# Soft mixture: the slots' bias in the place of phi's first row, instead of bias matmuls

## The diff under test

GpSimd subtracts phi's first row, loaded into every partition (1 MB), from all of phi in eight pieces during the third attention, one piece in each of its units 16 to 23. SyncE then loads the slots' bias into the place of the first row. ScalarE, when it keeps a turned tile for the mixture, sets the first feature to 1 (scale 0 and bias 1 in partition 0), which takes two operations per tile instead of one. The bias matmuls and the making of the bf16 parts are gone.

```diff
@@ -174,6 +175,11 @@
         a = self.nc.scalar
         bank = self.banks[self.turn_bank["ln", s, b]]
         a.wait_ge(*self.of_tile(self.xn_turned, s, b))
+        if s == Soft.s:
+            a.activation(self.xnT[:, 0, b * P:(b + 1) * P], bank[:, 0:P], ACT.Identity, scale=self.not_first,
+                         bias=self.ident[:, 0:1]).then_inc(*self.astep.up())
+            a.activation(self.xnT[:, 1, b * P:(b + 1) * P], bank[:, P:2 * P], ACT.Copy).then_inc(*self.xnT_ready[s % 2].up())
+            return
         a.activation(self.xnT[:, :, b * P:(b + 1) * P], bank[:, 0:KD * P].rearrange("p (k t) -> p k t", k=KD),
                      ACT.Copy).then_inc(*self.xnT_ready[s % 2].up())
...
@@ -210,7 +216,8 @@
         for i in range(2):
             v.tensor_reduce(c.par[:, i:i + 1], halves[:, i, :], AX.X, ALU.add).then_inc(*c.consts.up())
         v.tensor_reduce(c.sixteens, c.ident.rearrange("p (c i r) -> p i c r", c=2, i=4), AX.XY, ALU.add).then_inc(*c.consts.up())
-        v.wait_ge(*c.consts.at(13))
+        v.tensor_scalar(c.not_first, c.ident[:, 0:1], -1.0, 1.0, ALU.mult, ALU.add).then_inc(*c.consts.up())
+        v.wait_ge(*c.consts.at(14))
         v.wait_ge(*c.gates_set.at(1))
     def pe(self):
...
@@ -643,8 +650,6 @@
                 c.ln_apply(self.s + 1, u // 2 - 3)
             for k in self.tail_steps(u):
                 self.tail.tail_dve(k, self.group, B)
-            if u == 12:
-                self.ahead.ahead_dve()
             if u < units:
                 self.dve_max(u)
             if 2 <= u <= units + 1 and u % 2 == 1:
...
@@ -719,6 +724,7 @@
                 c.ln_power(self.s + 1, b)
             for x in self.behind[u]:
                 self.pool_project(x)
+            self.ahead.ahead_pool(u)
...
@@ -1564,36 +1567,11 @@
             self.c.ln_keep(self.s + 1, k - 2)
-class BiasParts:
-
-
-    def __init__(self, c):
-        self.c = c
-        c.limit = SBUF_END
-        self.y, self.part = c.high("slot_bias", [ST, P]), c.high("slot_bias_parts", [ST, 3, P], BF16)
-        self.dram = c.dram("phi_b_parts", [3, SLOTS], BF16)
-        self.loaded, self.split, self.stored = (c.named("slot_bias_loaded", 16), c.named("slot_bias_split"),
-                                                c.named("slot_bias_stored", 16))
-
-    def dve(self):
-        v, c = self.c.nc.vector, self.c
-        v.wait_ge(*self.loaded.at(1))
-        for n in range(3):
-            v.tensor_copy(self.part[:, n, :], self.y).then_inc(*(self.split if n == 2 else c.vstep).up())
-            if n < 2:
-                v.wait_ge(*c.vstep.now())
-                v.tensor_tensor(self.y, self.y, self.part[:, n, :], ALU.subtract).then_inc(*c.vstep.up())
-                v.wait_ge(*c.vstep.now())
-
-    def sp(self):
-        c, q = self.c, self.c.nc.sync
-        q.dma_start(self.y, c.d["phi_b"].rearrange("a (s p) -> (a s) p", p=P)).then_inc(*self.loaded.up())
-        q.wait_ge(*self.split.at(1))
-        q.dma_start(self.dram.rearrange("n (s p) -> s n p", p=P), self.part).then_inc(*self.stored.up())
-        q.wait_ge(*self.stored.at(1))
-
-
 class Soft:
+
+
+
+
...
@@ -1604,22 +1582,29 @@
         self.c = c
         c.limit = SBUF_END
         self.phi, self.phi_at = c.high("phiT", [P, KD, SLOTS]), c.limit
-        self.phib = c.high("phi_b_parts", [3, SLOTS], BF16)
+        self.phi_first = c.high("phi_first_row", [P, SLOTS])
         self.low = c.limit
-        self.phi_loaded = c.named("phi_loaded", 16)
-
-    def ahead_dve(self):
-        pass
+        self.phi_loaded, self.bias_row_loaded = c.named("phi_loaded", 16), c.named("slot_bias_loaded", 16)
+        self.phi_less_first = c.named("phi_less_first_row")
     def ahead_sp(self):
         q = self.c.nc.sync
-        q.dma_start(self.phib, self.c.bias_parts.dram).then_inc(*self.phi_loaded.up())
+        q.dma_start(self.phi_first, self.c.d["phiT"][0:1, 0, :].to_broadcast([P, SLOTS])).then_inc(*self.phi_loaded.up())
         q.dma_start(self.phi, self.c.d["phiT"]).then_inc(*self.phi_loaded.up())
+
+    def ahead_pool(self, u):
+
+        g, n = self.c.nc.gpsimd, u - 16
+        if n == 0:
+            g.wait_ge(*self.phi_loaded.at(2))
+        if 0 <= n < 8:
+            part, cs = self.phi[:, n // 4, n % 4 * 512:(n % 4 + 1) * 512], slice(n % 4 * 512, (n % 4 + 1) * 512)
+            g.tensor_tensor(part, part, self.phi_first[:, cs], ALU.subtract).then_inc(*self.phi_less_first.up())
     def begin(self, front):
         c, sig, self.front = self.c, self.c.named, front
         self.group, self.nd, self.ne, self.nl, self.nc = 4, 8, 7, 3, 3
-        c.at, c.limit = c.floor, self.low
+        c.at, c.limit = c.floor, self.phi_at
         t = c.tmp
         self.acc = t("slot_sums", [P, ST, D])
         disp_at = c.at
...
@@ -1672,8 +1657,8 @@
         c.take(j)
         cs = slice(j * 512, (j + 1) * 512)
         for k in range(KD):
-            t.matmul(c.banks[j], c.xnT[:, k, b * P:(b + 1) * P], self.phi[:, k, cs], start=k == 0, stop=False)
-        t.matmul(c.banks[j], c.onesb[0:3, 0:P], self.phib[:, cs], start=False, stop=True).then_inc(*self.logits_made.up())
+            mm = t.matmul(c.banks[j], c.xnT[:, k, b * P:(b + 1) * P], self.phi[:, k, cs], start=k == 0, stop=k == KD - 1)
+        mm.then_inc(*self.logits_made.up())
     def pe_less_max(self, b, j):
...
@@ -1754,7 +1739,8 @@
     def pe(self):
         c, t, half = self.c, self.c.nc.tensor, ST // 2
-        t.wait_ge(*self.phi_loaded.at(2))
+        t.wait_ge(*self.phi_less_first.at(8))
+        t.wait_ge(*self.bias_row_loaded.at(1))
         self.pe_tile(0, [])
         for b in range(B):
             if b + 1 < B:
...
@@ -2002,6 +1988,8 @@
     def sp(self):
         c, q = self.c, self.c.nc.sync
+        q.wait_ge(*self.phi_less_first.at(8))
+        q.dma_start(self.phi[0:1, 0, :], c.d["phi_b"]).then_inc(*self.bias_row_loaded.up())
         q.wait_ge(*self.front.o_projected.at(B))
         self.sp_load_expert(0)
         for b in range(B):
```

More of the change, by code:

```diff
@@ L70, in __init__ @@
         self.sixteens = self.sb("sixteen_of_64", [P, 4])
+        self.not_first = self.sb("all_but_first", [P, 1])
         self.gates = self.sb("gates", [P, 8])
@@ L222, in act @@
         a.activation(c.gates, c.gates, ACT.Tanh).then_inc(*c.gates_set.up())
-        a.wait_ge(*c.consts.at(13))
+        a.wait_ge(*c.consts.at(14))
     def load_x(self, b):
@@ L1115, in __init__ @@
         self.router_loaded, self.shared_loaded = c.named("router_loaded", 16), c.named("shared_loaded", 16)
-    def ahead_dve(self):
-        if self.layer == 0:
-            self.c.bias_parts.dve()
+    def ahead_pool(self, u):
+        pass
     def ahead_sp(self):
         c, q = self.c, self.c.nc.sync
-        if self.layer == 0:
-            c.bias_parts.sp()
         q.dma_start(self.router, c.d[f"L{self.layer}_router"]).then_inc(*self.router_loaded.up())
@@ L2486, in program @@
     emit(begin)
-    c.bias_parts = BiasParts(c)
     moe0 = Moe(c, 0, E0, I0, 1)
```

## The program it belongs to

```python
def _layernorm(x, axis=-1, eps=1e-05):
    m = jnp.mean(x, axis=axis, keepdims=True)
    v = jnp.var(x, axis=axis, keepdims=True)
    return (x - m) / jnp.sqrt(v + eps)
...
    logits = (jnp.einsum('tzd,ed->tze', x, phi_w) + phi_b).reshape(t, z, n, p)
    D = jax.nn.softmax(logits, axis=3)
    C = jax.nn.softmax(logits, axis=2)
    X_tilde = jnp.einsum('tznp,tzd->npd', D, x)
    X_tilde = jnp.clip(X_tilde, -33000.0, 65000.0)
    ...                                   # normalized over d, tanh
    Y_tilde = jnp.einsum('npd,ndH->npH', X_tilde, expert_w) + expert_b[:, None, :]
    Y = jnp.einsum('tznp,npH->tzH', C, Y_tilde)
...
x = x + jnp.tanh(g_xattn[2]) * _L2_xattn_ref(_layernorm(x, axis=-1), ...)
x = x + jnp.tanh(g_ffn[2]) * _L2_ffn_ref(_layernorm(x, axis=-1), ...)
```

## Where the time went without the edit

| | us |
|---|---|
| time, median of 3 | 2406.59 |
| the profiled execution's own time | 2405.36 |
| its span | 2404.1 |
| TensorE matmul busy | 2151.6 (89%) |
| VectorE busy | 1211.3 (50%) |
| ScalarE busy | 732.3 (30%) |
| GpSimd busy | 510.1 (21%) |

### One profiled run, no edit

How to read it: one execution, slowest core, us unless ns; L and a number is a source line. 1 busy time by engine, 2 the same in 40 slices (tenths; PEclk the granted TensorE clock), 3 DMA queues, 4 the chain that set the end, 5 groups by cost and what they waited for, 6 DMA issues and landing times.

```text
span 2404.1 us, 39357 instructions
## 1 busy us (share of the span) xinstructions
PE 2151.6 (89%) x15753; PEld 1559.8 (65%) x15753; DVE 1211.3 (50%) x2673; ACT 732.3 (30%) x1465; POOL 510.1 (21%) x737
## 2 busy tenths in 40 slices
PE   6898799878996999996798799998999999998887
PEld 3455688634555999993355255576876777775587
DVE  3564122244453222225466977767752554555487
ACT  3432111133311111112342333322224344332553
POOL 2321200164331400006321322320000000000265
PEclk9997899989996999997799999998999999998889
DMA  2002777411003449972100111186300000000000
GB/s 93 2 1 79 276 286 286 152 36 38 12 10 143 148 149 332 336 266 59 48 1 19 52 71 53 71 299 244 105 36 1 1 1 1 1 19 1 1 17 21
DMA packets 63996, 226.36 MB, mean 94 GB/s; under 512 B 13876, under 2 KB 38980, under 8 KB 48840
## 3 DMA queue, kind: packets, MB, share of 16 engines
q1 hardware_dynamic: 59208, 211.27, 24.6%
q0 software_dynamic: 4608, 12.59, 1.6%
HBM read 182.40 MB, written 41.43 MB: 93 GB/s over the span
## 4 chain that ended last, share of the span: by engine, by line
PE 80%; DVE 9%; POOL 4%; issue 4%; ACT 3%; DMA 1%; SPq 0%; DVEq 0%; POOLq 0%; ACTq 0%
PE bank L1217 14%; PE bank L1231 7%; PE bank L848 5%; PE bank L1786 5%; PE bank L1728 5%; PE bank L1675 4%; PE bank L472 4%; PE bank L449 4%; PE bank L405 3%; PE bank L137 3%; PE bank L906 3%; PE bank L916 3%; PE bank L841 2%; PE bank L440 2%; PE bank L445 2%
## 5 line engine op out<-in xcount | busy, mean ns | idle before, releaser
L1217 PE MATMUL bank<-block_T,expert_w 128*128 128x128 f32 (+1 forms) x2352 | 280.1, 278 | 1.6 <-issue 1.6
L1217 PEld LDWEIGHTS bank<-block_T,expert_w 128*128 128x128 f32 (+1 forms) x2352 | 271.5, 189 | 14.1 <-issue 9.3
L1395 DVE TENSOR_TENSOR hidden<-silu,bank 128x256 f32<-128x256 f32 x202 | 78.8, 390 | 292.9 <-ACT silu L1285 292.9
L154 POOL TENSOR_SCALAR ln_var_eps<-ln_mean_var 128x1 f32<-128x1 f32 x128 | 31.6, 247 | 873.2 <-DVE ln_mean_var L149 872.8
L1285 ACT ACTIVATE silu<-bank 128x256 f32<-128x256 f32 x202 | 72.5, 359 | 416.8 <-PE bank L1217 416.8
L540 ACT ACTIVATE probsT<-bank 128x512 f32<-128x512 f32 x192 | 104.2, 594 | 311.0 <-PE bank L449 310.7
L182 DVE SCALAR_TENSOR_TENSOR x_residual<-bank,gates,x_residual 128x256 f32<-128x256 f32 x80 | 38.7, 484 | 266.3 <-PE bank L483 144.2
L588 DVE TENSOR_REDUCE row_max<-bank 128x4 bf16<-128x512 f32 x192 | 123.1, 683 | 73.4 <-PE bank L427 72.8
L1468 POOL DMA_INDIRECT gathered<-sorted_y,pos_int x48 | 48.8, 1017 | 491.1 <-DMA sorted_y<-block_out 479.5
L137 PE MATMUL bank<-identity,x_normed 128*128 128x128 f32 x256 | 57.1, 311 | 100.8 <-DVE x_normed L162 91.0
L1231 PE MATMUL bank<-expert_w,hidden 128*128 128x256 f32 (+1 forms) x588 | 141.6, 383 | 0.0
(11 more groups left out here) (281 smaller groups left out, 4150.2 us busy)
## 6 DMA issues: line engine op xcount, KB each, us to landing
expert_w<-in_L_experts SPq DMA_DIRECT2D x39, 1536.0 KB, 8.9
expert_w<-in_L_experts SPq DMA_DIRECT2D x23, 2176.0 KB, 8.7
combine_exp_rows<-slot_logits SPq DMA_DIRECT2D x16, 1024.0 KB, 3.8
expert_w<-in_expert_w SPq DMA_DIRECT2D x11, 1024.0 KB, 7.7
dispatch<-combine_exp_rows SPq DMA_DIRECT2D x10, 1024.0 KB, 4.8
block_rows<-sorted_x SPq DMA_DIRECT2D x62, 128.0 KB, 8.6
sorted_y<-block_out SPq DMA_DIRECT2D x62, 128.0 KB, 8.8
slot_logits<-combine_exp_rows SPq DMA_DIRECT2D x6, 1024.0 KB, 4.8
```

What stands on the lines that cost most here:

```text
L1217: mm = t.matmul(c.banks[o][0:m, at:at + P], w[:, col:col + m], x_in[:, k, :], start=k == 0, stop=k == KD - 1)
```

## Timing with the edit

Faster: a run takes 0.62% less time than it did.

The changed kernel takes 2390.9 us (2389.98 to 2392.36), against 2406.11 us (2404.64 to 2407.0) for the kernel before in the same comparison: ratio 0.9938, 95% interval 0.9925 to 0.9951, 15.2 us less.

The account below looks back on a forecast made before the run. TensorE was taken to bound most of the mixture's first half, VectorE its four tiles from 1330 to 1390 us. Sum: 2406.6 - 15 (eleven tiles) - 1 (four) - 1.3 (first) - 0.3 (bias parts) + 1.5 (added work) = 2390.5 us, range 2386 to 2396.

Parts of the forecast that it names:

- The eleven tiles at TensorE's limit: Mixture's first half, about 1390 to 1571 us: four bias matmuls fewer per tile save 1.28 to 1.5 us, together 14 to 16.
- VectorE's room: Same eleven tiles: VectorE, waiting 1.46 us for last logits and 2.11 for sums, can follow about 1.4 us.
- The four tiles at VectorE's limit: Mixture from 1330 to 1390 us: VectorE is the limit with GpSimd beside it, so perhaps 1 us gain together.
- a rival of 20 us: GpSimd's subtractions hold VectorE and the first four tiles' clock stays low: over 20 us together, 2412 us; chance of slower 0.02.
- The first tile: Mixture's first tile, with nothing to overlap: gives back its 1.3 us.
- The added work: GpSimd's eight subtractions in the third attention, ScalarE's second operation per tile, bias row transfer: 1.5 us charged for all.
- The bias parts in the first attention: First attention: leaving out the bias parts gives 0.3 us.
- the last tile's end: Mixture's last tile: no separate term; ScalarE's about 0.2 us more is on the path only there, within the charge.

## Afterwards

### Why the prediction was right, and which of its terms were off

The forecast was 2390.5 us (2386 to 2396), and the changed kernel takes 2390.9 us. The main cause is the one that was named: 64 small bias matmuls leave TensorE in the mixture's first half, where TensorE set the pace for eleven of sixteen tiles. With these matmuls alone left out of the old kernel it takes 2392.2 us against 2405.1 us, and its tiles there have the same 15.25 us as after the whole change, down from 16.51.

- **The eleven tiles at TensorE's limit: 14 to 16 us forecast, from four matmuls of 0.32 us in each tile and little more; 13.8 us measured** (180.88 to 167.07 us). The mechanism was right, but the parts were not the forecast ones. Taking the matmuls out frees TensorE by 16.51 - 14.64 = 1.87 us per tile and not by 1.28 to 1.5: 4 x 0.32 us for the matmuls, 0.39 us because three float32 groups in a row take 5.15 instead of 5.54 us, and 0.20 us because the two subtractions of maxima no longer stand right behind a bias matmul (0.22 instead of 0.32 us each). Only 1.26 us of it became time. With the bias left out in two of four banks the tile already fell by 1.03 us, to 15.48.
- **VectorE's room: 1.4 us forecast, 1.26 us measured.** The forecast took VectorE to follow until its wait for a tile's last logits (1.46 us) was used up. What closed was another path, a ring through both engines: slot sums from TensorE, then VectorE's two dispatch products and the maxima of bank 1 (the second 512 slots), then TensorE's subtraction of them, which stands ahead of the next sums in TensorE's order. After the change TensorE waits 0.45 us per tile there. When VectorE takes those maxima ahead of the second product the wait is gone, the tile falls to TensorE's own 14.64 us and the kernel to 2384.9 us.
- **The four tiles at VectorE's limit: 1 us gain forecast, 2 us loss measured** (59.12 to 61.11 us). These are the tiles behind the first, and this step failed. With less work between its waits TensorE was granted less of its clock, 0.84 instead of 0.89 from 1326 to 1387 us. A group of four float32 matmul records behind the wait of 4.7 us then took 3.62 us, at half the clock, so at 1.2 instead of 2.4 GHz, and VectorE waited 0.35 to 0.78 us in each tile for the logits, 2.27 us together instead of 0.53. With the waits filled by unused matmuls, and nothing else changed, the clock was 0.97, no such wait was left, the four tiles took 58.42 us and the kernel 2388.2 us. Some 0.3 of the 2 us is another thing, one dispatch product of 4.47 instead of 4.18 us beside GpSimd. With only the bias matmuls left out of the old kernel the four tiles took 60.98 us, so the loss is not one of the added work. The forecast named this risk only as part of a rival of 20 us; it is real, and it costs about 2 us against the kernel before and 2.7 us against a filled wait. On the two levels the Trainium skill, "TensorE: Matmul & The Clock Gate", Part 1 ("The HAM clock gate"), says that the default state is throttled and activity releases it, with 1.2 and 2.4 GHz as the two states. The trace agrees: a group takes 1.88 us or, when it lies wholly in a slow stretch (granted clock 0.50 from 1352.4 to 1355.8 us), 3.62 us, and in the groups of 3.2 us the clock rose on the way (0.57 from 1337.1 to 1340.1 us).
- **The first tile: 1.3 us forecast, 1.75 us measured**, by the same undercounting of what a bias matmul costs its neighbours.
- **The added work: 1.5 us charged, nothing measured.** From 1003 us to the first logits the two kernels take 313.72 and 313.69 us. GpSimd's subtractions took 1.26 us each (1.1 us was forecast), and in the window from 1230 to 1290 us VectorE's residual updates idled 17.3 instead of 15.3 us, 10.3 of it for GpSimd; but TensorE was busy for 55.85 us of that window in both kernels and waited there for ScalarE alone. With only the bias matmuls left out, and so without the added work, the stretch from near 1003 us to the first logits took 313.59 us. The Trainium skill, "SBUF — State Buffer", "Who interferes with whom", says that a VectorE instruction with two SBUF inputs contends with a GpSimd instruction that reads SBUF. The trace agrees in the mixture, where the dispatch product takes 1.22 us alone and 4.18 us beside GpSimd's subtraction of the slot maxima.
- **The bias parts in the first attention: 0.3 us forecast, nothing measured.** The changed kernel was 0.37 us ahead at 24 us of the span, before that work, and 0.33 us ahead at 304 us, behind it.

That the sum came within 0.4 us of the measured time is in part luck. It forecast a gain of 16.1 us, and the traces show 13.27 us in the mixture: the forecast had 1.2 us too much for the eleven tiles, 3 us for the four tiles (the wrong sign) and 0.3 us each for the bias parts and for the last tile's end, against 1.5 us charged for work that cost nothing and 0.45 us too little for the first tile. What brought the times closer is no part of its mechanism: the kernel before took 2406.1 us in the comparison, where the sum started from 2406.6, and the medians are 15.2 us apart, where the two profiled spans are 14.5 us apart. The other 1.23 us of the two spans lie in stretches whose code is unchanged: 0.36 us of start-up, and 0.87 us behind the start of the last tile's sums, where the other kernels' profiles scatter over 3 us (820.4 to 823.4 us from there to the end) for the same code.

### What to carry to other kernels

A small matmul between large ones can cost more than its own time: here each bias matmul cost 0.47 us (1.87 / 4) where it held TensorE for 0.32, so folding the bias into the contraction freed more than the row of the bias shows. That it is bf16 among float32 does not explain it, since the subtraction of the maxima, also bf16, does not make the group behind it longer. How much of it becomes time is not read from the other engine's idle time, but from the path that crosses both engines: ask which result TensorE needs back next, and how late it is made. Once the old limit falls, look at the order of work on the second engine: one line moved gave 6 us more here, after 15 us for the removal. And where TensorE is not the limit, taking work from it can make the kernel slower there (59.12 to 61.11 us).

### What the runs showed of the hardware that was not expected

- A float32 group of four 128 x 512 records takes 1.91 us in the chain right behind a bias matmul (3 rows, bf16), and 1.72 us in an unbroken row or right behind a subtraction of the maxima (128 rows, bf16). In the kernel before the weight load of such a group starts only when the bias matmul ends (1320.46 us for both in the timelines of weight loads and matmuls). The Trainium skill, "TensorE: Matmul & The Clock Gate", Part 2, "Step-by-step: what each phase is for", says that the next tile's weights load while this tile's matmul runs; that holds here among float32 matmuls, and why not behind the bias matmul no run here shows.
- Unused matmuls in TensorE's waits took 2.7 us off the four tiles. Behind the waits of 4.4 to 4.7 us the groups took 3.19 to 3.62 us, and behind the filled ones 1.88. But a long wait is not the only thing that lets the clock fall: in the kernel with the filled waits twelve records took 7.01 instead of 5.31 us behind waits of 1.26, 0.20 and 0.20 us. No run here shows the rule.
- With half of the bias matmuls kept, the four tiles were the slowest of all (62.54 us, clock 0.81 to 0.82), so the loss there does not grow evenly with the work taken out. Part of this shows in the trace: the last bank keeps its bias matmul, and it stands behind the slow group (0.38 to 0.60 us there), so VectorE waits 4.04 us in all for the last logits of the four tiles, where it waits 2.27 us after the whole change.
